# Attention of an adaLN block: Q and K spread by permutation products, masks on TensorE, decay sums by DMA, and a new order

### What is the reference?

```python
# first half: a state-space mixer (4 heads, shown without its carry between blocks)
A_cumsum = cumsum(A)                       # decay sums, A = dt * -exp(A_log)
Lmat = exp(_segsum(A))                     # exp(cs[l] - cs[s]), lower triangle
Y = einsum(C, B, Lmat, X) + ...            # then gate, layernorm, W_in3, residual x
# second half: attention (16 heads of 8), then a mixture of experts
h = layernorm(x) * (1 + scale) + shift
xn = rmsnorm(h)
q, k, v = xn @ wq, xn @ wk, xn @ wv
q = q * cos + rotate_half(q) * sin         # the same for k
scores = where(causal, -inf, q @ k.T * 8 ** -0.5)
h = h + softmax(scores) @ v @ wo
out = x + gate * (top-2 of 8 experts of rmsnorm(h))
```

### What was edited?

Q and K are computed transposed from a normed and scaled input (`HS`), with columns of the weights in strip order and a second, turned copy for the rotation; after the rotation one high and one low part are spread over the row strips by products with 0/1 matrices (`PERM`, loaded by DMA, rounded to float32r by VectorE). Scores and probabilities are issued group by group, round the four strips, so that a step fills four banks. The causal mask is added to the scores by a product of the identity and the mask; the row maximum is one reduction per bank. The decay sums are transposed once, written to DRAM, and read back to all partitions by one DMA per batch; GpSimd masks them and ScalarE takes the exponential of them with the negative sum of the row as bias. The normed input of the attention is kept in `H2` and not in `HX`. The modulations are fixed pair by pair of batches and not all at once. `ORDER` and `BANKS` are new.

```diff
-                    def b_seg(t):
-                        def step(b, p):
-                            pe.wait_ge(g_done.sem, g_done.at(b, t + 1))
...
-                            pe.matmul(BANK[f"seg{t}"][:], UP, G[t][:].rearrange("p h l -> p (h l)"),
-                                      start=True, stop=True).then_inc(seg_ps.sem, 1)
...
-                    def b_qkv(t):
+                    def b_qk(use, first):
                         def step(b, p):
                             pe.wait_ge(hxt_ev.sem, hxt_ev.at(b, 1))
...
+                            for i in range(2):
+                                last = pe.matmul(BANK[use][:, i * L:(i + 1) * L],
+                                                 WQKV[:, (first + i) * D:(first + i + 1) * D],
+                                                 HXT[:].rearrange("p t d -> p (t d)"), start=True, stop=True)
+                            last.then_inc(qkv_ps.sem, 1)
                         return step
...
-                    def c_qkt(t):
+                    def b_kq(k):
                         def step(b, p):
-                            pe.wait_ge(qk_lo.sem, qk_lo.at(b, 2))
-                            for qk in range(2):
-                                n = 2 * t + qk
-                                free(f"qkt{n}", b)
-                                for g in range(NG):
-                                    last = pe.transpose(
...
+                            for n in range(2):
+                                use = f"kq{2 * (1 - k) + n}"
+                                free(use, b)
+                                for i in range(2):
+                                    for m, part in enumerate((QKH, QKL)):
+                                        last = pe.matmul(BANK[use][:, i * L:(i + 1) * L], PERM[:, k, m, 2 * n + i, :],
+                                                         part[:, k, :], start=(m == 0), stop=(m == 1))
+                                last.then_inc(kq_ps.sem, 1)
...
-                    def c_s(n):
+                    def c_s(part):
...
-                            for i, g in enumerate(gs):
-                                last = pe.matmul(BANK[f"s{n}"][:, i * w:(i + 1) * w],
-                                                 QT[p][rows, g, t * 128:(t + 1) * 128], KT[p][rows, g, 0:w],
-                                                 start=True, stop=True)
-                            last.then_inc(s_ps.sem, 1)
...
+                            for j in range(NJ):
+                                free(f"s{part * NJ + j}", b)
+                                if part == 0:
+                                    pe.matmul(BANK[f"s{j}"][:], IDR[:],
+                                              MASKR[:].unsqueeze(1).to_broadcast([128, NG, 128]),
+                                              start=True, stop=False)
+                            for i in range(NG if part == 0 else 2):
+                                for j in range(NJ):
...
+                                    rows = slice(32 * j, 32 * j + MROW)
+                                    last = pe.matmul(BANK[f"s{part * NJ + j}"][:, i * w:(i + 1) * w],
+                                                     QT[p][rows, gs[i], t * 128:(t + 1) * 128],
+                                                     KT[p][rows, gs[i], 0:w], start=(part > 0 and i == 0),
+                                                     stop=(part == 0 and i == NG - 1))
...
-                    def c_p(n):
+                    def c_p(r):
...
-                            free(f"p{n}", b)
+                            for j in range(NJ):
+                                free(f"p{r * NJ + j}", b)
...
+                                for j in range(NJ):
+                                    rows = slice(32 * j, 32 * j + MROW + 2)
+                                    last = pe.matmul(BANK[f"p{r * NJ + j}"][:, i * w:(i + 1) * w],
+                                                     KT[p][rows, g, k], QT[p][rows, g, q], start=True, stop=True)
...
-                            nc.scalar.activation(EL[t][:].rearrange("p h l -> p (h l)"),
-                                                 BANK[f"seg{t}"][:], ACT.Exp).then_inc(seg_ev.sem, 1)
+                            for h in range(NH):
+                                at = (b * 2 + t) * NH + h
+                                last = nc.scalar.activation(EL[t][:, h, :], CSROW[:, t, h, :], ACT.Exp,
+                                                            bias=NCS[:, at:at + 1])
...
-                                last = nc.vector.tensor_tensor_reduce(
-                                    out=JUNK[:, n % 2, i * w:(i + 1) * w],
-                                    in0=BANK[f"s{n}"][:, i * w:(i + 1) * w], in1=MASK[:, 256 - w:256],
-                                    scale=1.0, scalar=-3e38, op0=ALU.add, op1=ALU.max,
-                                    accum_out=MX[:, t, j, g:g + 1])
-                            last.then_inc(s_max.sem, 1)
+                            nc.vector.tensor_reduce(MX[:, t, j, gs[0]:gs[-1] + 1],
+                                                    BANK[f"s{n}"][:].rearrange("p (g w) -> p g w", g=len(gs)),
+                                                    axis=mybir.AxisListType.X, op=ALU.max).then_inc(s_max.sem, 1)
...
-                            nc.gpsimd.tensor_tensor(
-                                G[t][:], TRI.unsqueeze(1).to_broadcast([128, NH, 128]),
...
+                            nc.gpsimd.affine_select(out=CSROW[:, t], in_=CSROW[:, t], compare_op=ALU.is_ge,
+                                                    fill=NEG, base=0, pattern=[[0, NH], [1, 128]],
+                                                    channel_multiplier=-1).then_inc(g_done.sem, 1)
...
-                    "pe": "Cp4-6 Cp5-6 Cqk0-5 Bcb-2 Cp6-6 Cpv0-6 Cp7-6 Cp8-6 Cs0-5 Cp9-6 Cs1-5 Cp10-6 Cs2-5 "
...
+                    "pe": "Cpv2-9 Cs2-8 Acst-2 Bhxt-7 Bcb-5 Cpv3-9 Bqk-7 Bqkr-7 Cm-8 Dxt-10 Aconv2-4 Cov0-9 Cov1-9 "
+                          "Bst-5 Bv-7 Dlg-10 Cot-9 Bhn-6 Cp0-8 By0-5 Drk-10 Bw3-6 Bkt-7 Bqt-7 Cp1-8 By1-5 Cwo-9 "
+                          "Asums Cp2-8 Bxt-4 Cs0-7 Cpv0-8 Cpv1-8 Cs1-7 Aconv0-3 Aconv1-3",
```

More of the change, by code:

```diff
@@ L78, with adaln_block @@
     (("cT", B), ("wmod", 6 * D)),
-    (("const", 640), ("wdtT", NH), ("w2T", DI), ("w1", CB * D), ("alog", NH), ("convb", CB), ("prelu", 1)),
-    (("lng", 2), ("lnb", 2), ("g1", 1), ("g2", 1), ("wr", E), ("wqkv", 3 * D), ("wo", D), ("w3T", 2 * D),
-     ("rope", 2 * T * AD), ("tables", sum(w for _, w in TABLES))),
+    (("const", 512), ("wdtT", NH), ("w2T", DI), ("w1", CB * D), ("alog", NH), ("convb", CB), ("prelu", 1)),
+    (("lng", 2), ("lnb", 2), ("g1", 1), ("g2", 1), ("wr", E), ("wqkv", 5 * D), ("wo", D), ("w3T", 2 * D),
+     ("rope", 2 * L), ("late", 1), ("tables", sum(w for _, w in TABLES))),
 )
-def adaln_block(nc, x, packs, convw, wg, wu, wd, out, xs, yt):
+def adaln_block(nc, x, packs, convw, perm, wg, wu, wd, out, xs, yt, csd):
     top = ExitStack()
@@ L104, in adaln_block @@
         CONST, W1, ALOG = (part[n] for n in ("const", "w1", "alog"))
-        WDT2 = PACK[0][:, 640:640 + NH + DI]
+        WDT2 = PACK[0][:, 512:512 + NH + DI]
         CONVB, PRELU, LNG, LNB, G1, G2 = (part[n] for n in ("convb", "prelu", "lng", "lnb", "g1", "g2"))
         WR, WQKV, WO = (part[n] for n in ("wr", "wqkv", "wo"))
+        LATE = part["late"]
         W3 = part["w3T"].rearrange("p (c d) -> p c d", c=2)
@@ L568, in adaln_block @@
                 XT = ms("XT", [128, T, DI])
[L569 to L572, removed]
+                CTT = ms("CTT", [128, L])
+                BC = ms("BC", [128, 128 + L])
+                BT, CBS = BC[:, 0:128], BC[:, 128:].rearrange("p (t l) -> p t l", t=T)
                 EL = [ms(f"EL{t}", [128, NH, 128]) for t in range(T)]
                 XD = ms("XD", [128, NH, HP])
-                ST = ms("ST", [NS, DI])
+                ST = ms("ST", [128, DI])
                 HV = ms("HV", [128, T, DI])
@@ L583, in adaln_block @@
                 GO = ms("GO", [128, T, D])
-                HX = [ms(f"HX{p}", [128, T, D]) for p in range(2)]
                 SS = ms("SS", [128, T])
                 HXT = ms("HXT", [128, T, D])
-                QK = ms("QK", [128, T, 2 * AH, AD])
+                HS = ms("HS", [128, T, D])
+                CSUM, NCS = ms("CSUM", [128, NT]), ms("NCS", [128, NT])
+                CST = ms("CST", [NT, 128])
+                CSROW = ms("CSROW", [128, T, NH, 128])
+                IDR, MASKR = ms("IDR", [128, 128], R), ms("MASKR", [128, 128], R)
                 V9 = [ms(f"V9{p}", [128, T, AH, 32]) for p in range(2)]
@@ L745, in score_block, with exp_block @@
                 def score_block(n):
-                    if n < 4:
-                        return n, 0, range(NG)
-                    return (n - 4) // 2, 1, range((n % 2) * 2, (n % 2) * 2 + 2)
+                    part, j = divmod(n, NJ)
```

(106 more changed lines are left out.)

352 lines of the change are left out of this document (161 added, 191 removed), and 27 rows, old and new, of the table ORDER.

### Where does the old version spend its time?

How to read it: one execution, slowest core, us unless ns; L and a number is a source line. 1 busy time by engine, 2 the same in 40 slices (tenths; PEclk the granted TensorE clock), 3 DMA queues, 4 the chain that set the end, 5 groups by cost and what they waited for, 6 DMA issues and landing times. The chain is left out here.

```text
span 501.8 us, 9885 instructions
## 1 busy us (share of the span) xinstructions
PE 405.4 (81%) x2778; PEld 324.7 (65%) x2778; DVE 307.5 (61%) x1247; ACT 245.5 (49%) x586; POOL 213.4 (43%) x248
## 2 busy tenths in 40 slices
PE   1796799589999999989999897968420799999940
PEld 1455587367778787867776675746220799999940
DVE  3525258688979888597798566471535254544526
ACT  1375445235858577375573646435160444555410
POOL 1211341533625547347464342523419059644430
PEclk9998799699999898796997676575755699999985
DMA  8203655000000000000000000006031111221116
GB/s 307 90 0 109 220 182 171 3 0 3 4 2 3 9 8 3 22 5 13 11 5 23 3 17 10 13 11 255 32 125 43 44 47 47 66 58 55 35 41 240
DMA packets 20996, 29.28 MB, mean 58 GB/s; under 512 B 2322, under 2 KB 17816, under 8 KB 20560
## 3 DMA queue, kind: packets, MB, share of 16 engines
q1 hardware_dynamic: 18240, 21.59, 12.9%
q0 software_dynamic: 2272, 4.43, 2.7%
q10 hardware_dynamic: 432, 2.62, 1.5%
HBM read 14.38 MB, written 14.25 MB: 57 GB/s over the span
## 5 line engine op out<-in xcount | busy, mean ns | idle before, releaser
L1332 DVE CUSTOM_DVE_ANT_0 JUNK<-bank,PACK 128x128 f32<-128x128 f32 (+1 forms) x256 | 75.2, 352 | 17.7 <-PE bank L891 17.7
L1125 ACT ACTIVATE PT<-bank 128x512 f32<-128x512 f32 x96 | 51.4, 607 | 17.2 <-PE bank L917 16.6
L1655 POOL DMA_INDIRECT rows_by_token<-YB,IDX x39 | 38.1, 977 | 47.9 <-DVE YB L1782 43.3
L1521 POOL TENSOR_SCALAR_AFFINE_SELECT PT<-PT 128x512 f32<-128x512 f32 x64 | 40.1, 635 | 33.8 <-ACT PT L1125 33.4
L917 PE MATMUL bank<-QT,KT 32*128 32x256 f32 (+1 forms) x256 | 43.5, 348 | 4.3 <-DMA QT<-MT 2.6
L277 POOL DMA_INDIRECT rows_by_expert<-XR,POS x32 | 32.1, 1004 | 34.4 <-DVE POS L271 28.2
L917 PEld LDWEIGHTS bank<-QT,KT 32*128 32x128 f32 x256 | 36.4, 240 | 12.5 <-issue 8.1
L891 PE MATMUL bank<-KT,QT 32*128 32x128 f32 (+1 forms) x256 | 43.2, 324 | 1.6 <-DVE MX L1332 1.0
L891 PEld LDWEIGHTS bank<-KT,QT 32*128 32x128 f32 x256 | 32.0, 209 | 11.5 <-issue 8.3
L1793 DVE TENSOR_TENSOR GU<-bank,SG 128x384 f32<-128x384 f32 x39 | 21.8, 558 | 27.7 <-ACT SG L1709 20.5
L768 PE MATMUL bank<-HTH,VH 128*128 128x256 f32 x96 | 32.7, 341 | 3.9 <-issue 3.9
(11 more groups left out here) (243 smaller groups left out, 1028.3 us busy)
## 6 DMA issues: line engine op xcount, KB each, us to landing
rows_by_expert<-EMPTY SPq DMA_DIRECT2D x8, 1040.0 KB, 5.4
XB<-rows_by_expert SPq DMA_DIRECT2D x39, 65.0 KB, 1.8
CW<-in_convw SPq DMA_DIRECT2D x4, 576.0 KB, 10.6
YL<-rows_by_token SPq DMA_DIRECT2D x4, 512.0 KB, 5.4
RAW<-in_wg SPq DMA_DIRECT2D x1, 1536.0 KB, 6.8
RAW<-in_wu SPq DMA_DIRECT2D x1, 1536.0 KB, 9.9
WD<-in_wd ACTq DMA_DIRECT2D x1, 1536.0 KB, 6.7
X<-in_x ACTq DMA_DIRECT2D x2, 512.0 KB, 7.1
```

What stands on the lines that cost most here:

```text
L1125: nc.scalar.activation(to, of, ACT.Exp, scale=AD ** -0.5).then_inc(p_ev.sem, 1)
L1332: last = nc.vector.tensor_tensor_reduce(out=JUNK[:, n % 2, i * w:(i + 1) * w], in0=BANK[f"s{n}"][:, i * w:(i + 1) * w], in1=MASK[:, 256 - ...
L1521: nc.gpsimd.affine_select(out=block, in_=block, compare_op=ALU.is_ge, fill=0.0, base=0, pattern=[[0, NG], [1, 128]], channel_multiplier=-1 ...
L1655: nc.gpsimd.indirect_dma_start(out=yt, out_offset=bass.IndirectOffsetOnAxis(ap=IDX[c % NX][:, j:j + 1], axis=0), in_=YB[i % NYB][:], in_of ...
```

### What were the times without the change?

| what | us |
|---|---|
| three executions | 497.78, 505.01, 508.39; median 505.01 |
| profiled execution, its span | 501.8, granted clock 0.835 of full |
| TensorE busy (products) | 405.4 (81%) |
| VectorE busy | 307.5 (61%) |
| ScalarE busy | 245.5 (49%) |
| GpSimd busy | 213.4 (43%) |

### What happened to the run time?

The changed kernel took 475.13 us (three executions, 473.76 to 476.87) against 505.01 us (497.78 to 508.39). Ratios here leave out executions that were slower than the fastest of the same kernel at a lower granted clock; of the last experiment these are three of four, the profiled one among them, so that only one of its times counts.

A forecast was written before the change was run, and what follows sets the result against it. TensorE was taken to bound the attention stretch. About 5.5 us less per batch, 44 us over eight, of which 65%, 29 us, arrives, less 4 us at the start, gave 505 - 25 = 480 us, range 458 to 500.

The forecast's parts named there:

- TensorE limits the stretch: Eight attention batches, about 75 to 325 us: TensorE is the limit, busy 24.80 of 25 us in the full middle.
- Strips: 0.12 us a product, 5.5 us saved per batch: 64 score and probability products per batch, issued round four strips: from about 12.5 us to 7 us of TensorE.
- Masks: 2 us per batch: Attention scores: masks as products, four of 512 columns and eight of 256, add about 2 us per batch on TensorE.
- Permutation products for transposes, 1 us saved: Attention, per batch: sixteen transposes of 0.18 us become sixteen permutation products of 0.12 us, saving 1 us.
- Decay products, 2.1 us saved: Attention, per batch: two decay products of 1.08 us on TensorE go, saving 2.1 us.
- Q, K and V, at most 1.1 us more: Attention, per batch: Q, K and V grow by 512 output columns, at most 1.1 us more on TensorE.
- Net 44 us off TensorE: Attention stretch: about 5.5 us less TensorE per batch net, 44 us over eight batches.
- VectorE's maxima cost no more: Attention on VectorE: 32 reductions, wide ones 0.36 us, become twelve of a bank each, costing no more.
- 65% of it arrives: Attention stretch: engines wait on each other in filling and draining rounds and late on, so 65%, 29 us, arrives.
- A late start, 4 us given back: Start of the kernel: first convolutions stand behind the decay sums, giving back 4 us.
- The rival: Scores need four banks at once: six 1 us stalls per batch, lower clock, 515 us; slower by over 2%: 0.09.

The follow-up runs named there:

- the last experiment: Kernel before, old order, two of three convolution products left out, decay and Q, K, V products in float32r: 496.6 us in the one execution that counts.

### Why was the prediction right?

The main cause: in the rounds of the pipelined batches TensorE has less to do, above all because its products of the attention scores and probabilities run on four row strips of the array at once. These 512 products took 86.7 us of TensorE before and 30.2 us after; with the decay products gone (18.8 us before) and the mask products added (24.1 us after), TensorE's busy time fell from 405.4 to 361.7 us. Between the row maxima of the first batch and those of the last it fell from 199.2 to 168.9 us, and the time from 213.3 to 193.1 us. With 384 other products added to the changed kernel, and nothing else changed, TensorE was busy 401.4 us again and the kernel took 510.1 us, not 475.1. Between the first and the last maxima 18.4 us of TensorE were put back, and the time there rose to 210.3 us: 17.2 of the 20.2 us gained were gone.

That is 20.2 of the 27.0 us by which the profiled execution became shorter. Another 11.1 us were gained ahead of the first batch's maxima, where TensorE is busy 8.4 us less but the strips' share of that is some 2.3 us, and 4.3 us were lost behind the last. Some 5 of the 11.1 us are seen on VectorE, which fixed the modulations of all batches in one go (from 81.0 to 87.3 us) while the first batch waited for it, and now fixes them pair by pair; no run tested this part. The forecast had no gain for it.

Point by point:

- *TensorE limits the stretch.* The forecast took that from 24.80 busy us in 25. For added work it holds: 39.7 us put on TensorE cost 35.0 us, 0.88 for each. For work left out it doesn't, in either kernel. Leaving the convolutions' low parts out of the kernel before took 17.5 us off TensorE and gave about 5 us; leaving the masks out of the changed kernel took 8 us off and gave nothing (477.9 us). In both the granted clock was lower than with the work in place (0.815 for 0.835, 0.840 for 0.861), so that part of what was left out came back as longer products. A busy share near 100% told what more work would cost, not what less would return.
- *Strips: 0.12 us a product, 5.5 us saved per batch.* Mis-sized: 0.059 us and 56.5 / 8 = 7.1 us. The sum was off on both sides: 64 products of 0.12 us are 7.7 us and not 7, and the 12.5 us for the kernel before add up the two widths as if they ran apart; where both are under way at once that counts the time twice, and the union is 86.7 / 8 = 10.8 us. After, it is 30.2 / 8 = 3.8 us, as the forecast priced the overlap as hidden weight loads with products still one after another. They run at the same time: eight products of 256 columns took 0.51 us from the first start to the last end. The Trainium skill says so (*TensorE: Matmul & The Clock Gate*, The mechanism): tiles of the array can each hold a different set of weights, and tiles of different row groups overlap. In its section Measured speedup vs the span model it gives 3.07 times for four row tiles of 512 columns. The trace is near it, with 128 and 256 columns: 86.7 / 30.2 = 2.9.
- *Masks: 2 us per batch.* Mis-sized: 24.1 / 8 = 3.0 us.
- *Permutation products for transposes, 1 us saved.* Mis-sized: 20.5 us where the transposes took 23.5, so 0.4 us per batch. The 0.12 us a product holds in places, not over all batches.
- *Decay products, 2.1 us saved; Q, K and V, at most 1.1 us more.* These held: 18.8 / 8 = 2.3 us, and (22.8 - 15.5) / 8 = 0.9 us more.
- *Net 44 us off TensorE.* Measured 39.0 us in the stretch that the sum was for. The 43.7 us of the whole span are close to the forecast by luck, as 4.2 us of them lie in the first 50 us, for which it had no term.
- *VectorE's maxima cost no more.* Right in direction: 60.0 us against 75.2 us and 21 us of reading accumulators. It matters little: with the old maxima put back and the mask products left out the changed kernel took 480.2 us, and the new maxima alone in the old kernel gained some 3 us.
- *65% of it arrives.* In the stretch 39.0 us of TensorE became 27.0 us of time, 0.69. The number came out by luck, as the 27.0 us include the 11.1 us ahead of the first maxima; from the first maxima to the last it is 20.2 / 30.4 = 0.66. The reason given (rounds that fill and drain) wasn't tested, and the fraction isn't a rate: from the changed kernel's load upward a us of TensorE cost 0.88 on average, and downward it gave nothing.
- *A late start, 4 us given back.* The convolutions do start late: VectorE works on their first result from 54.4 us on, where it was from 49.2 us. But this is made good before the attention begins, and the first batch's maxima are ready at 113.0 us, where they were at 124.1 us. So in place of 4 us lost, 11.1 us were gained; the loss is in the tail, 4.3 us, which was not forecast.
- *The rival: four banks free at once, 6 us of stalls per batch, a lower clock, 515 us.* The stalls are there and are small, 11.5 us for banks held by maxima, exponentials and copies in all eight batches, 1.4 us per batch. The granted clock of the stretch rose from 0.82 to 0.86 of full.

What stays open is the new order. With TensorE's load put back the kernel took 510.1 us against 499.0 us of the kernel before, measured alongside, so no gain of the order by itself is seen; but the load was put back in other places than it was taken from, 22.5 us of it ahead of the first maxima. Whether the old order could have turned 44 us off TensorE into time isn't known: 17.5 us off gave 5, and with more left out the executions lay between 496.6 and 522.9 us, at granted clocks of 0.72 to 0.78. The strips' overlap alone in the old order wasn't tried.

### What carries over to other kernels?

When many short products use part of the array's rows, put those of different row strips into one step with a bank each, and look at the union of their time, not at the length of one: here the length stayed at 0.33 us while the union fell to a third. Before adding up savings on the busiest engine, price both directions with one run each, by leaving work out and by adding some: here a us of TensorE cost 0.88 to add and gave 0 to 0.5 to remove, and the granted clock has to be read with it. A gain expected from one part of a change can be tested by giving that engine its old load back; put it back in the part of the span where it was taken off, and compare the times part by part.

### What did the runs show of the hardware that was not expected?

- The overlap of strips doesn't need products issued in rotation. With four (or two) products in a row on one strip, then the next strip, sixteen took 0.70 us against 0.67 us, and the kernel 476.4 us. With a product over all 128 rows between two strips, the same 512 products took 144.2 us and the kernel 654.8 us, at a granted clock of 0.737 in place of 0.861. So it is the full-height product between strips that breaks the overlap, and the lower clock adds to it.
- The normalisation on VectorE (L1269, 128x256) takes 860 ns, where it took 536 ns before. In the changed kernel it can run while GpSimd splits Q and K:

```profile
259.22 1.25 POOL L1524 TENSOR_TENSOR QKL<-TA,QKH 128x512 fp32r<-128x512 f32 x1 [0.97 <-ACT QKH L1118]
259.36 1.59 DVE L1269 TENSOR_SCALAR HN<-HV,MVB,RSB 128x256 f32<-128x256 f32 x2
```

  TensorE then waits for it, 8.4 us in the stretch, its largest wait there. Another instruction of VectorE (L1314) takes 0.43 us at a time when GpSimd has no work and 0.75 us while GpSimd masks probabilities:

```profile
82.95 0.43 DVE L1314 TENSOR_TENSOR GO<-GO,MB 128x256 f32<-128x256 f32 x1
...
152.29 2.85 POOL L1533 TENSOR_SCALAR_AFFINE_SELECT PT<-PT 128x512 f32<-128x512 f32 x4
153.90 0.75 DVE L1314 TENSOR_TENSOR GO<-GO,MB 128x256 f32<-128x256 f32 x1
```

  That the two slow each other down fits these rows; no run tested it.
